# Two attentions of a four-layer kernel: scores in 32-row pieces, sums through the value product, routing inside the tile loop

## What was changed

The attention of layers 0 and 2 is written anew. Queries and keys are cut into pieces of 32 rows (two heads of 16 or four heads of 8), and ScalarE writes one masked copy of the keys per head of a piece as it copies them out of PSUM; VectorE and GpSimd spread no more keys. A score product has 32 rows instead of 128. Columns of ones beside the values give the sums of the exponentials, and the result of the value product is scaled instead of the probabilities. In layer 0 VectorE subtracts the maxima as before, and the means of the heads are taken out of the weights once instead of out of every tile; in layer 2 chunks 0 and 1 of four leave the maximum to ScalarE as a bias, one exponential per head. The output bias comes in by a one-row product. The routing of each tile runs inside the loop, one to three steps behind; the separate routing block is gone. Each engine follows a fixed order of tasks per step (layer 0: 22 steps, layer 2: 29). Rotary tables are made at the kernel's start, and the experts' block asks for the next weights on ScalarE's queue.

```diff
+        def make_ropes(dve):
...
+                make_ropes(dve)
...
-        def route_part(layer, key, nw):
...
-        def narrow_attention(layer, key, hd, wq, wo, k_weights, v_weights, keys_main):
...
-            def spread_keys(eng, i, f):
-                eng.wait_ge(sem(qkT), at(qkT, i, per(qkT)))
-                if not first(i):
-                    eng.wait_ge(sem(scores), at(scores, i, 0))
-                for b in range(2):
-                    eng.tensor_tensor(
-                        kb[:, f, b, :, :],
-                        qkT_n[:, 2 + f, b * SEQ:(b + 1) * SEQ].unsqueeze(1).broadcast_to([P, in_half, SEQ]),
-                        head_mask[:, 0:in_half].unsqueeze(2).broadcast_to([P, in_half, SEQ]), ALU.mult)\
...
-                    def sum_exps(i):
-                        dve.wait_ge(sem(ex), at(ex, i, chunks))
-                        dve.tensor_reduce(ssum[:, 0:chunks, 0, :], E[:, 0:chunks, :, :], AX, ALU.add).then_inc(sem(sm), 1)
-                        dve.wait_ge(sem(sm), at(sm, i, 1))
-                        dve.reciprocal(srec[:, 0:chunks, 0, :], ssum[:, 0:chunks, 0, :]).then_inc(sem(rec), 1)
...
+        def narrow_attention(layer, key, hd, wq, k_weights, v_weights, wo, xn_r, xT_r):
+            split = layer == 0
+            heads, chunks = DIM // hd, DIM // hd // 8
+            pairs, same = heads // 2, 32 // hd
+            quarters = 4 // chunks
+            segs = [(0, MAIN), (MAIN, SEQ)] if split else [(0, SEQ)]
+            by_head = chunks_by_head[layer]
...
+            r = routing(layer, moe_key, xn_r, xT_r)
...
+                    def score(i, g):
+                        pe.wait_ge(sem(qkT), at(qkT, i, 1))
+                        n = score_no["scores", i, g]
+                        if n >= 3:
+                            _, j, h = score_at[n - 3]
+                            if split:
+                                pe.wait_ge(sem(scaled[h]), at(scaled[h], j, 1))
+                            else:
+                                pe.wait_ge(sem(pT[h]), at(pT[h], j, 1))
+                        bank = score_bank_of(i, g)
+                        for c in range(quarters):
+                            q = quarters * g + c
+                            dims = slice(32 * q, 32 * q + 32)
+                            if c == 1:
+                                pe.wait_ge(sem(scores[g]), at(scores[g], i, 1))
+                            for f in range(2):
+                                place = (2 * c + f) * same * SEQ
+                                for b in range(2):
+                                    rows = slice(b * SEQ, (b + 1) * SEQ)
+                                    mm = pe.matmul(bank[rows, place:place + same * SEQ], qT_n[dims, f, rows],
+                                                   kb[dims, f, :, rows], start=True, stop=True)
+                            mm.then_inc(sem(scores[g]), 1)
...
+                    def values(i, g):
+                        pe.wait_ge(sem(v_in), at(v_in, i, 1))
+                        pe.wait_ge(sem(pT[g]), at(pT[g], i, 1))
+                        if i >= 1 and not split:
+                            pe.wait_ge(sem(o_in), at(o_in, i - 1, 1))
+                        for a in range(4):
+                            pair = (a % 2) * 4 + 2 * g + a // 2 if split else (a // 2) * 8 + 2 * g + a % 2
+                            place = a if split else pair
                             for b in range(2):
                                 rows = slice(b * SEQ, (b + 1) * SEQ)
...
+                    def copy_qk(i):
+                        wait_turned(act, "qk", i)
+                        bank = turn_bank_of("qk", i)
+                        if i >= 1:
+                            for g in range(chunks):
+                                act.wait_ge(sem(scores[g]), at(scores[g], i - 1, quarters))
+                        q_in = bank[:, 0:2 * P].rearrange("p (f t) -> p f t", f=2)
                         if not split:
-                            act.activation(qkT_n[:, :, :], bank_t[1][:, :].rearrange("p (a t) -> p a t", a=4), ACT.Copy)\
-                                .then_inc(sem(qkT), 1)
+                            act.activation(qT_n[:, :, :], q_in, ACT.Copy, scale=float(hd) ** -0.5)
+                            for m in range(same):
+                                ins = act.activation(kb[:, :, m, :], bank[:, 2 * P:4 * P].rearrange("p (f t) -> p f t", f=2),
+                                                     ACT.Copy, scale=l2_mask[:, m:m + 1])
...
+                    def exps(i, g):
+                        if g >= by_head:
+                            act.wait_ge(sem(low[g]), at(low[g], i, 1))
+                            act.activation(E[:, g, :, :], E[:, g, :, :], ACT.Exp).then_inc(sem(ex[g]), 1)
+                            return
+                        act.wait_ge(sem(smx[g]), at(smx[g], i, len(segs)))
+                        if i >= 1:
+                            act.wait_ge(sem(p_turned[g]), at(p_turned[g], i - 1, 1))
+                        bank = score_bank_of(i, g)
+                        for h in range(8):
+                            for n, (a, e) in enumerate(segs):
+                                ins = act.activation(E[:, g, h, a:e], bank[:, h * SEQ + a:h * SEQ + e], ACT.Exp,
+                                                     bias=smax[:, g, n, h:h + 1])
+                        ins.then_inc(sem(ex[g]), 1)
...
+                    def find_max(i, g):
+                        dve.wait_ge(sem(scores[g]), at(scores[g], i, quarters))
+                        if i >= 1 and g < by_head:
+                            dve.wait_ge(sem(ex[g]), at(ex[g], i - 1, 1))
+                        src = score_bank_of(i, g)[:, :].rearrange("p (h k) -> p h k", h=8)
                         for n, (a, e) in enumerate(segs):
-                            dve.tensor_reduce(smax[:, g, n, :], src[:, :, a:e], AX, ALU.max).then_inc(sem(smx), 1)
+                            dve.tensor_reduce(smax[:, g, n, :], src[:, :, a:e], AX, ALU.max, negate=True)\
+                                .then_inc(sem(smx[g]), 1)
+                    def lower(i, g):
+                        if i >= 1:
+                            dve.wait_ge(sem(p_turned[g]), at(p_turned[g], i - 1, 1))
+                        src = score_bank_of(i, g)[:, :].rearrange("p (h k) -> p h k", h=8)
                         for n, (a, e) in enumerate(segs):
-                            dve.wait_ge(sem(smx), at(smx, i, nseg * g + n + 1))
-                            dve.tensor_tensor(E[:, g, :, a:e], src[:, :, a:e],
-                                              smax[:, g, n, :].unsqueeze(2).broadcast_to([P, 8, e - a]), ALU.subtract)\
-                                .then_inc(sem(sub), 1)
...
+                    def scale_part(i, g):
+                        dve.wait_ge(sem(pv[g]), at(pv[g], i, 1))
+                        part = pv_bank(i, g)[:, 0:4 * wide].rearrange("p (n c) -> p n c", c=2 * hd + 2)
+                        inverse = srec[:, g, :, :].rearrange("p n h -> p (n h)").rearrange("p (n h) -> p n h", h=2)
+                        dve.reciprocal(inverse, part[:, :, 2 * hd:2 * hd + 2]).then_inc(sem(rec[g]), 1)
+                        dve.wait_ge(sem(rec[g]), at(rec[g], i, 1))
+                        dve.tensor_tensor(o_parts[:, g * 256:(g + 1) * 256].rearrange("p (n h d) -> p n h d", n=8, h=2),
+                                          part[:, :, 0:2 * hd].rearrange("p n (h d) -> p n h d", h=2),
+                                          inverse.unsqueeze(3).broadcast_to([P, 8, 2, hd]), ALU.mult).then_inc(sem(scaled[g]), 1)
+                    def sum_parts(i):
+                        for g in range(2):
+                            dve.wait_ge(sem(scaled[g]), at(scaled[g], i, 1))
+                        if i >= 1:
+                            wait_turned(dve, "o", i - 1)
+                        both = o_parts.rearrange("p (q f n c) -> p q f n c", f=2, n=2, c=2 * hd)
+                        dve.tensor_tensor(o_sb.rearrange("p (f q c) -> p q f c", f=2, q=4), both[:, :, :, 0, :], both[:, :, :, 1, :],
+                                          ALU.add).then_inc(sem(o_in), 1)
...
+                    def scale_o(i):
+                        for g in range(chunks):
+                            dve.wait_ge(sem(pv[g]), at(pv[g], i, 1))
+                        if i >= 1:
+                            wait_turned(dve, "o", i - 1)
+                        part = bank_o[:, 0:pairs * wide].rearrange("p (n c) -> p n c", c=wide)
+                        inverse = srec[:, 0:2, :, :].rearrange("p a n h -> p (a n h)").rearrange("p (n h) -> p n h", h=2)
+                        dve.reciprocal(inverse, part[:, :, 2 * hd:2 * hd + 2]).then_inc(sem(rec[0]), 1)
+                        dve.wait_ge(sem(rec[0]), at(rec[0], i, 1))
+                        dve.tensor_tensor(o_sb.rearrange("p (n h d) -> p n h d", n=pairs, h=2),
```

(274 more changed lines are left out.)

924 lines of the change are left out of this document (343 added, 581 removed).

## The computation

```python
    def _L0_xattn_ref(x, y, Wq, bq, Wk, bk, Wv, bv, Wkv_dca, bkv_dca, qn_w, qn_b, kn_w, kn_b, kn_dca_w, kn_dca_b, Wo, bo):
        ...
        def _ln(t, w, b):
            m = jnp.mean(t, axis=-1, keepdims=True)
            v = jnp.var(t, axis=-1, keepdims=True)
            return (t - m) * jax.lax.rsqrt(v + EPS) * w + b
        ...
        kv_dca = (y_dca @ Wkv_dca + bkv_dca).reshape(b, DCA, 2, H, HD)
        k_dca = _ln(kv_dca[:, :, 0], kn_dca_w, kn_dca_b)
        v_dca = kv_dca[:, :, 1]
        ...
        q = _ln((x @ Wq + bq).reshape(b, s1, H, HD), qn_w, qn_b)
        ...
        ctx = _attn(qT, k.transpose(0, 2, 1, 3), v.transpose(0, 2, 1, 3))
        ...
        ctx_dca = _attn(qT, k_dca.transpose(0, 2, 1, 3), v_dca.transpose(0, 2, 1, 3))
        ...
        ctx = ctx + DCA_WEIGHT * ctx_dca
        return ctx @ Wo + bo
    ...
    def _L0_ffn_ref(x, w_gate, wi_0, wi_1, wo):
        ...
        top_logits, top_idx = jax.lax.top_k(logits, K)
        weights = jax.nn.softmax(top_logits, axis=-1)
        ...
    def _L2_xattn_ref(x, ctx, pos_map, ctx_pos_map, Wq, Wkv, Wout, bout):
        ...
        q = apply_axial_rope(q, pos_map)
        k = apply_axial_rope(k, ctx_pos_map)
        scale = 1.0 / np.sqrt(HEAD_DIM).astype(np.float32)
        logits = jnp.einsum('bqhd,bkhd->bhqk', q, k) * scale
        w = jax.nn.softmax(logits, axis=-1)
        attn = jnp.einsum('bhqk,bkhd->bqhd', w, v)
        attn = attn.reshape(b, n, N_HEADS * HEAD_DIM)
        return attn @ Wout + bout
    ...
    x = x + jnp.tanh(g_xattn[0]) * _L0_xattn_ref(_layernorm(x, axis=-1), ctx_1024, L0_xattn_Wq, L0_xattn_bq, L0_xattn_Wk, L0_xattn_bk, L0_xattn_Wv, L0_xattn_bv, L0_xattn_Wkv_dca, L0_xattn_bkv_dca, L0_xattn_qn_w, L0_xattn_qn_b, L0_xattn_kn_w, L0_xattn_kn_b, L0_xattn_kn_dca_w, L0_xattn_kn_dca_b, L0_xattn_Wo, L0_xattn_bo)
    x = x + jnp.tanh(g_ffn[0]) * _L0_ffn_ref(_layernorm(x, axis=-1), L0_ffn_w_gate, L0_ffn_wi_0, L0_ffn_wi_1, L0_ffn_wo)
```

## Baseline

| | |
|---|---|
| time, median of 3 runs | 2042.24 us (2038.84 to 2046.19) |
| profiled execution | 2039.81 us, its span 2038.2 us |
| PE / PEld busy | 1680.6 us (82%) / 1195.0 us (59%) |
| DVE / ACT / POOL busy | 1237.2 us (61%) / 714.6 us (35%) / 746.9 us (37%) |
| granted TensorE clock, mean | 0.886 |

### Its profile

How to read it: one execution, slowest core, us unless ns; L and a number is a source line. 1 busy time by engine, 2 the same in 40 slices (tenths; PEclk the granted TensorE clock), 3 DMA queues, 4 the chain that set the end, 5 groups by cost and what they waited for, 6 DMA issues and landing times. The chain is left out here.

```text
span 2038.2 us, 33530 instructions
## 1 busy us (share of the span) xinstructions
PE 1680.6 (82%) x11140; PEld 1195.0 (59%) x11140; DVE 1237.2 (61%) x2964; ACT 714.6 (35%) x2353; POOL 746.9 (37%) x911
## 2 busy tenths in 40 slices
PE   2788876588999999996993787777399799999986
PEld 1455545365666666764551454455266588888875
DVE  1688886244666666653335988997233465665554
ACT  1243331244566555561331343342033222222211
POOL 2566554334555555441113544442511211110000
PEclk9788885798999999997996888887599899999987
DMA  9523104334000000002215000003222110000001
GB/s 360 195 123 130 40 2 168 122 120 121 18 27 27 25 29 30 17 14 72 94 66 160 14 20 19 15 9 109 100 92 73 43 37 23 25 19 14 12 3 42
DMA packets 91580, 134.10 MB, mean 66 GB/s; under 512 B 19563, under 2 KB 77685, under 8 KB 88085
## 3 DMA queue, kind: packets, MB, share of 16 engines
q1 hardware_dynamic: 69888, 72.41, 10.9%
q0 software_dynamic: 14832, 40.52, 6.0%
q10 hardware_dynamic: 6692, 19.03, 2.4%
HBM read 66.51 MB, written 65.40 MB: 65 GB/s over the span
## 5 line engine op out<-in xcount | busy, mean ns | idle before, releaser
L1936 PE MATMUL bank_s<-qk_all,o_all 128*64 128x512 f32 x384 | 143.0, 879 | 70.6 <-DVE E L2189 50.7
L800 PE MATMUL bank_p<-ffn_w,E 128*128 x468 | 174.3, 496 | 0.5 <-issue 0.3
L883 DVE SCALAR_TENSOR_TENSOR E<-E,bank_p 128x128 f32<-128x128 f32 (+2 forms) x117 | 40.8, 349 | 218.9 <-ACT E L849 218.9
L778 POOL DMA_DIRECT2D expert_rows<-qk_all x117 | 63.4, 542 | 275.6 <-DVE qk_all L895 274.3
L1876 POOL TENSOR_TENSOR qk_all<-o_all,head_mask 128x512 f32<-128x512 f32 (+1 forms) x64 | 112.0, 1771 | 130.5 <-ACT o_all L2040 95.9
L1394 POOL TENSOR_TENSOR rnorm<-ssq_e,minus_half 128x4 f32<-128x4 f32 x128 | 134.7, 1052 | 10.1
L220 POOL TENSOR_TENSOR var<-mv,ln_eps 128x1 f32<-128x1 f32 x48 | 14.5, 302 | 328.0 <-DVE mv L202 328.0
L1634 PE MATMUL bank_y<-attn_w,o_all 128*128 128x256 f32 x512 | 118.0, 385 | 10.5 <-DVE o_all L1740 10.5
L1582 PE MATMUL bank_p<-xcT,attn_w 128*128 128x128 f32 x1024 | 123.3, 279 | 1.2 <-ACT xcT L1659 1.2
L1269 PE MATMUL bank_y<-attn_w,o_all 128*128 128x256 f32 x512 | 121.2, 380 | 1.2 <-DVE o_all L1484 1.2
L1582 PEld LDWEIGHTS bank_p<-xcT,attn_w 128*128 128x128 f32 x1024 | 119.8, 194 | 3.6 <-ACT xcT L1659 1.8
(11 more groups left out here) (380 smaller groups left out, 4217.0 us busy)
## 6 DMA issues: line engine op xcount, KB each, us to landing
expert_rows<-ffn_w ACTq DMA_DIRECT2D x1, 17280.0 KB, 47.1
expert_rows<-ffn_w SPq DMA_DIRECT2D x10, 1728.0 KB, 5.7
PT<-expert_rows SPq DMA_DIRECT2D x117, 128.0 KB, 2.0
expert_rows<-qk_all POOLq DMA_DIRECT2D x117, 128.0 KB, 2.0
c_tok<-in_ctx_dram SPq DMA_DIRECT2D x64, 64.0 KB, 1.9
attn_w<-in_L_xattn_Wq_dram SPq DMA_DIRECT2D x2, 2048.0 KB, 7.8
attn_w<-in_L_xattn_Wo_dram SPq DMA_DIRECT2D x2, 2048.0 KB, 16.2
ffn_w<-in_L_ffn_Wd_dram SPq DMA_DIRECT2D x3, 1024.0 KB, 11.8
```

The lines of the kernel that those rows point to most:

```text
L778: pool.dma_start(scratch_blocks[layer % 2][r], rows_out[:, j % RING, :]).then_inc(rows_stored[j % RING], 16)
L800: mm = pe.matmul(bank_p[j % 2][:, 0:2 * hid], rowsT[:, j % 2, k, :], wgu[k][:, e, :], start=(k == 0), stop=(k == KC - 1))
L1936: mm = pe.matmul(bank_s[g % 2][rows, :], qkT_n[:, f, rows], kb[:, f, b, h0:h0 + 8, :], start=True, stop=True)
```

## Forecast, written ahead of the run

VectorE led in layer 2, with TensorE close in layer 0; TensorE was to become layer 2's limit. Savings of 59 + 19 (paces) + 89 (routing gaps less pipeline fill) + 5 (rotary tables) = 172 us gave 1870 us, range 1805 to 1935.

## Measured

Change in run time: -2.7%.

The changed kernel took 1984.95 us (median of 4 runs, 1980.04 to 1995.32) against 2040.97 us before: a ratio of 0.9729, 95% interval 0.968 to 0.9777. It is faster by 56 us, a third of the 172 us that were forecast, and above the range.

What follows compares the result with a forecast made beforehand.

Steps and rivals of the forecast that it cites:

- layer 2's gap behind the attention: Layer 2, last residual step to first stored expert block: 93.2 us before, of which some 35 us should remain.
- TensorE's work in layer 2: Layer 2's attention loop: 13.5 to 14 us a tile on TensorE, the limit; tile 18.2 to 14.5 us, saving 59 us.
- the pace: Layer 0's attention loop: a tile goes from 15 to 13.8 us, which over 16 tiles saves 19 us.
- the gap behind the attention: Routing stage behind layer 0's attention: 90.6 us before, some 35 us should remain, a saving of 55.6 us.
- a longer fill of the pipeline: Layers 0 and 2: deeper pipelines take longer to fill, costing 10 to 15 us a layer, 25 us in all.
- The rival of the prediction: Both attention loops: cross-engine waits make tiles 20 us (layer 0) and 23 (layer 2), kernel about 2105 us; slower: chance 0.03.

## Review

### Why the prediction was wrong

**The main cause.** In layer 2 TensorE ran at the lower of its two clock levels for most of the loop, although it was busy all the time, with the rewritten score products in its stream, which use 32 of its 128 rows. In the middle of the loop it was busy 160.00 of 160 us at a granted clock of 0.66 (1.2 GHz is 0.50, 2.4 GHz is 1.00). With nothing changed but the rows of these products, 128 instead of 32, the clock there was 1.00, a tile took 13.65 instead of 20.0 us on the mean, and the kernel 1885.18 instead of 1984.95 us. The scores then have other values, but with the 32 rows and the kernel's own output kept, and two products of 128 rows added ahead of each chunk of scores (eight heads), the clock was 1.00 as well (1100 to 1220 us). The rows account for 100 us of the 115 us by which the forecast of 1870 us was too low; of the other 15, 12 are layer 2's gap behind the attention, 47.0 us with the 128-row scores where some 35 were forecast.

**The step that failed.** The forecast put TensorE's work in layer 2 at 13.5 to 14 us a tile, and so a tile at 14.5 us, and said nothing of the clock at which the new products would run. The old kernel's TensorE was busy 181.27 of 240 us there at a clock of 0.87, and a time taken over from it holds only if a fuller TensorE keeps at least that clock. The work itself was sized well: 14.33 us a tile in the middle of the loop at the full clock, 13.65 on the mean. The clock was not: with the 32-row products it was 0.66, with the 128-row ones 1.00, and TensorE was busy all the time in both. The old profile did not show this: its scores had 128 rows, and its clock of 0.83 to 0.92 in stretches of 20 us went with 14.3 to 15.8 us busy.

The Trainium skill (TensorE: Matmul & The Clock Gate, section "Why this matters for your kernels") names idle gaps between bursts of products as what lowers the clock inside a kernel. The trace here shows a second way: the clock at 0.50 from 1320 to 1360 us with TensorE busy 40.00 of 40 us. The same section says that a product of 32 rows alone takes as long as one of 128, and that the gain is in running tiles side by side; here the trace agrees: 374 ns against 379 ns at the full clock, so the 32 rows saved TensorE nothing.

**Layer 0 came out as forecast, in part by luck.** Its tile was forecast at 13.5 to 14 us; VectorE's residual steps are 13.47 us apart (111.94 and 125.41 us). In sum the forecast saved 62 us up to layer 0's first stored block: 19 by the pace and 55.6 by the gap behind the attention, less 12.5 for a longer fill of the pipeline. The block came 63.5 us sooner. By the residual steps of both kernels the parts were about 14 us by the pace, 51 by the gap and 1 lost in the fill, so errors of about 5 to 11 us cancelled. Its scores have 32 rows too, and the clock stayed at 1.00 from 100 to 240 us. It does not stay there in every execution: where one product was added per chunk of layer 2, with layer 0 left as it was, the profiled run had 0.66 from 100 to 120 us with TensorE busy 19.86 of 20. Layer 0 has more products of 128 rows per tile (two projections of keys, values of two kinds); that this is what keeps its clock up fits the outcome of the products added in layer 2, but was not tried in layer 0.

**The rival of the prediction** was a loop paced by waits between the engines, 20 us a tile in layer 0 and 23 in layer 2. Layer 2 did take 20 us, but not for that reason: the trace shows no wait of TensorE in the middle of the loop (160.00 of 160 us busy). With ScalarE relieved of the 16 single-head exponentials of a tile the kernel took 1977.35 us, no difference that the intervals show, and the clock stayed at 0.59 to 0.76.

**The gap behind the attention was undersized.** The forecast left some 35 us in each layer from the last tile's residual step to the first stored block. It was 38.9 us in layer 0 (287.91 to 326.78) and 46.7 us in layer 2 (1375.66 to 1422.37); with 128-row scores still 47.0 us (1272.55 to 1319.51). The trace shows two delays that I had not counted, both where the experts' block now asks for the next weights on ScalarE's queue. ScalarE's timeline of the changed kernel, in layer 0 and in layer 2:

```profile
303.25 14.09 ACTq L165 DMA_DIRECT2D gcol<-in_L_xattn_gq_dram  x1
317.37 0.45 ACTq L165 DMA_DIRECT2D gcol<-in_L_xattn_gk_dram  x1
...
1395.06 15.67 ACTq L165 DMA_DIRECT2D mask_u<-in_mask_BxS_bf_dram  x2
1410.78 0.66 ACT L724 ACTIVATE E<-bank_t 128x256 f32<-128x256 f32 x2 [27.75 <-issue]
```

In layer 2 two small loads of the mask, asked for right behind four loads of weights (5 MB), hold ScalarE for 15.67 us, and it copies the first rows only at 1410.78 us; TensorE had turned the first of them at 1401.89. In layer 0 a load of one column of norm weights holds it for 14.09 us, and the next load of the same size takes 0.45: the hold is not the price of such a load. That it comes from standing behind the weights is likely, but not shown. The second delay is that the rows themselves arrive later: from 1375 to 1412 us a block of them landed 8.1 us after its issue (median), against 2.0 us in the old kernel (1450 to 1475 us), while the weights were moving. The old kernel copied these rows 7.6 us after the last scatter's issue in layer 2 (1471.12 after 1463.49), the new one 23.8 us after (1410.78 after 1387.03). About half of the difference is there when TensorE turns the first rows (6.9 us after the scatter before, 14.9 now), the rest is ScalarE's. A run with these loads elsewhere was not made, so what they cost in the end is read from the trace, not tested.

### What to carry to other kernels

A plan that makes TensorE the limit has to ask which clock its products will get: read the granted clock in stretches beside the busy time, and treat "busy 20.00 of 20 us at 0.50" as a finding of its own, not as a full engine. Cutting a product from 128 to 32 rows saved no time here (374 against 379 ns, and 1.08 us for a chunk of eight heads either way) and cost the clock in layer 2; where masked operands save work on other engines, interleave them with enough 128-row products (here two per chunk of scores held the clock in the profiled loop, one did not in every run) or keep their rows. When a time is far off, hold the stage boundaries of both traces against each other first: here two rows, the first stored block of each of the two layers, showed that all the gain lay in layer 0.

### What the runs showed of the hardware that was not expected

- TensorE's clock stayed at 0.50 for 40 us in layer 2 of the changed kernel while its record had no idle time at all (1320 to 1360 us).
- More work made the kernel faster: 128 added products of 128 x 128 by 256 columns, from 1984.95 to 1963.17 us.
- With half of them the time varied from 1945.33 to 2029.56 us between runs of the same kernel, more than any other kernel here.
